# A graph attention kernel: order of gathers, selections and distance squares within a step

## The edit

TensorE now makes all the source gathers of a step (for g+2) at its head, ahead of the turn, where the second stood at the end of the step; the edge products and q then end the step. VectorE moves the selection of the second tile from before the messages of the next step to behind the first one's, and in a step the order is: score, select tile 0 of g+2, messages, one-hot for tile 0 of g+3, select tile 1 of g+2, one-hot for tile 1 of g+3. ScalarE squares all eight distances right behind the exponential, ahead of its copy of the turned rows, and makes the one-hot of the destinations between that copy and the copy of k and v. The number and sizes of all operations in the loop stay.

```diff
--- before.py
+++ after.py
@@ -768,8 +768,8 @@
 
                         last = isinstance(g, int) and g + 1 == G
                         ahead = pe_tiles(g + 2, (j + 2) % SLOTS)
-                        for k in range(ahead)[0:1]:
-                            gather_x(first_q(i, j + 2), parity_of(odd, j + 2, 0))
+                        for k in range(ahead):
+                            gather_x(first_q(i, j + 2) + k, parity_of(odd, j + 2, k))
                         turned = pe_tiles(g + 1, (j + 1) % SLOTS)
                         if turned:
                             turn_x(g + 1, i, j + 1)
@@ -780,8 +780,6 @@
                         if not last:
                             multiply_edges(g + 1, i + (j + 1) // SLOTS, (j + 1) % SLOTS)
                             fetch_q(g + 1, i + (j + 1) // SLOTS, (j + 1) % SLOTS)
-                        for k in range(ahead)[1:2]:
-                            gather_x(first_q(i, j + 2) + 1, parity_of(odd, j + 2, 1))
 
                     pe.wait_ge(xg_padded, 1)
                     multiply_edges(0, 0, 0)
@@ -842,20 +840,19 @@
                             make_onehot_t(g + 2, i2, slot2)
                         act.wait_ge(score_clipped, g + 1)
                         act.activation(p_ps[j % 2][:, 0:n], score_c[j % 2][:, 0:n], ACT.Exp).then_inc(exp_made, 1)
+                        if ahead:
+                            square_distances(g + 2, 0, T)
                         if turned:
                             act.wait_ge(x_turned, g - (PE_FROM - 2))
                             act.copy(xg_t_sb[:, :], turn_bank[:, 0, :]).then_inc(x_turned_kept, 1)
                         if ahead:
-                            square_distances(g + 2, 0, T // 2)
+                            make_onehot(g + 2, slot2)
                         if turned:
                             act.wait_ge(kv_projected, first_q(i, j + 1) + turned)
                             if not (isinstance(g, int) and g + 1 < SLOTS):
                                 act.wait_ge(msg_made, g - SLOTS + 2)
                             act.copy(kv[:, (j + 1) % SLOTS, T - turned:T, :], turn_sum[:, 0:turned, 3, :])\
                                .then_inc(pe_kv_made, 1)
-                        if ahead:
-                            square_distances(g + 2, T // 2, T)
-                            make_onehot(g + 2, slot2)
 
                     for g in range(2):
                         make_onehot_t(g, 0, g)
@@ -945,23 +942,26 @@
                         dve.wait_ge(score_summed, g + 1)
                         dve.tensor_scalar(score_c[slot % 2][:, 0:n * H], score[slot % 2][:, 0:n * H], -CLIP, CLIP,
                                           ALU.max, ALU.min).then_inc(score_clipped, 1)
-                        if pe_tiles(g + 1, (j + 1) % SLOTS) == 2:
-                            select_x(g + 1, i, j + 1, 1, odd)
-                        if pe_tiles(g + 2, (j + 2) % SLOTS) == 2:
-                            make_src_onehot(g + 2, i, j + 2, 1, odd)
+                        ahead = pe_tiles(g + 2, (j + 2) % SLOTS)
+                        farther = pe_tiles(g + 3, (j + 3) % SLOTS)
+                        if ahead:
+                            select_x(g + 2, i, j + 2, 0, odd)
                         dve.wait_ge(exp_made, g + 1)
                         dve.tensor_tensor(msg[:, slot % 2, 0:n, :].rearrange("p t (h d) -> p t h d", d=D),
                                           kv[:, slot, 0:n, F:2 * F].rearrange("p t (h d) -> p t h d", d=D),
                                           p_ps[slot % 2][:, 0:n * H].rearrange("p (t h) -> p t h", h=H)
                                           .unsqueeze(3).to_broadcast([P, n, H, D]),
                                           ALU.mult).then_inc(msg_made, 1)
-                        if pe_tiles(g + 2, (j + 2) % SLOTS):
-                            select_x(g + 2, i, j + 2, 0, odd)
-                        if pe_tiles(g + 3, (j + 3) % SLOTS):
+                        if farther:
                             make_src_onehot(g + 3, i, j + 3, 0, odd)
+                        if ahead == 2:
+                            select_x(g + 2, i, j + 2, 1, odd)
+                        if farther == 2:
+                            make_src_onehot(g + 3, i, j + 3, 1, odd)
 
                     dve.memset(xg_sb[:, :, 1, :], 0.0).then_inc(xg_padded, 1)
-                    make_src_onehot(PE_FROM, 0, PE_FROM, 0, 0)
+                    for k in range(PE_OF[PE_FROM % SLOTS]):
+                        make_src_onehot(PE_FROM, 0, PE_FROM, k, 0)
                     for g in range(SLOTS):
                         step(g, 0, g, 0)
                     with dve.Fori(0, (ITERS - 2) // 2) as two:
```

## The computation

```python
N, H, D = 6250, 4, 16
Qh = (x @ Wq.T + bq).reshape(N, H, D)
Kh = (x @ Wk.T + bk).reshape(N, H, D)
Vh = (x @ Wv.T + bv).reshape(N, H, D)
Ee = (edge_attr @ We.T + be).reshape(-1, H, D)
score = (Kh[src] * Qh[dst] * (1.0 / np.sqrt(D)) * Ee).sum(-1)
score = jnp.exp(jnp.clip(score, -5.0, 5.0))
msg = Vh[src] * score[..., None]
wV = jax.ops.segment_sum(msg, dst, num_segments=N)
x = _layernorm(x + wV.reshape(N, H * D), axis=-1)
```

## The kernel as it stood

| what | value |
|---|---|
| time, median of 3 runs | 1643.55 us (1643.26 to 1644.42) |
| the profiled execution | 1644.59 us, span 1642.8 us |
| TensorE matmuls busy | 1567.1 us (95%) |
| VectorE busy | 1430.1 us (87%) |
| ScalarE busy | 931.1 us (57%) |
| GpSimd busy | 1218.2 us (74%), and 382.3 us of issue before its gathers |
| ScalarE's copy of the turned rows (L847) | 265 ns each |
| kq (L931) waits for gathered rows, all of the span | 74.5 us |
| of these after 1590 us | 12.0 us in 3 waits |

### Its profile

How to read it: one execution, slowest core, us unless ns; L and a number is a source line. 1 busy time by engine, 2 the same in 40 slices (tenths; PEclk the granted TensorE clock), 3 DMA queues, 4 the chain that set the end, 5 groups by cost and what they waited for, 6 DMA issues and landing times. The chain is left out here.

```text
span 1642.8 us, 58065 instructions
## 1 busy us (share of the span) xinstructions
PE 1567.1 (95%) x18046; PEld 1407.6 (86%) x18046; DVE 1430.1 (87%) x2542; ACT 931.1 (57%) x2857; POOL 1218.2 (74%) x1298
## 2 busy tenths in 40 slices
PE   6599999999999999999999999999999999999993
PEld 6599898898888888888888888888888888888883
DVE  6598998998988898889888989889888889988985
ACT  3555655655655655655555555555555565565562
POOL 6677777777777777777777777777777777777774
PEclk8799999999999999999999999999999999999995
DMA  9755555555555555555555555555555555555541
GB/s 300 170 148 142 140 146 141 144 144 141 141 146 141 137 138 150 140 136 144 144 139 140 145 141 139 138 145 142 141 138 145 143 138 138 150 140 137 148 115 61
DMA packets 197529, 236.36 MB, mean 144 GB/s; under 512 B 95864, under 2 KB 122592, under 8 KB 197312
## 3 DMA queue, kind: packets, MB, share of 16 engines
q1 hardware_dynamic: 156992, 152.99, 33.0%
q0 software_dynamic: 40512, 83.05, 22.1%
HBM read 228.46 MB, written 7.40 MB: 144 GB/s over the span
## 5 line engine op out<-in xcount | busy, mean ns | idle before, releaser
L293 POOL DMA_INDIRECT kv<-kv_table,idx x1266 | 1200.3, 948 | 393.8 <-issue 382.3
L744 PE MATMUL xg_bank<-x_hi,src_onehot 128*128 128x448 f32 x2422 | 903.6, 373 | 7.3 <-DVE src_onehot L882 0.9
L745 PE MATMUL xg_bank<-x_lo,src_onehot 128*128 128x448 f32 x2422 | 882.8, 364 | 0.0
L744 PEld LDWEIGHTS xg_bank<-x_hi,src_onehot 128*128 128x128 f32 x2422 | 454.6, 188 | 53.9 <-issue 12.0
L745 PEld LDWEIGHTS xg_bank<-x_lo,src_onehot 128*128 128x128 f32 x2422 | 455.2, 188 | 32.7
L821 ACT ACTIVATE distance<-iota_w,dst_neg 128x64 f32<-128x64 f32 x1612 | 429.0, 341 | 0.0
L882 DVE TENSOR_TENSOR src_onehot<-r_row,xg_bank 128x896 fp32r<-128x896 f32 x346 | 372.8, 1078 | 0.0
L894 DVE SCALAR_TENSOR_TENSOR x_sel<-iota_v,src_block,xg_bank 128x448 f32<-128x448 f32 x346 | 234.5, 678 | 62.5 <-PE xg_bank L745 55.6
L847 ACT COPY xg_t_sb<-turn_sum 128x128 f32<-128x128 f32 x198 | 52.6, 265 | 362.9 <-PE turn_sum L754 354.4
L900 DVE TENSOR_REDUCE xg_sb<-x_sel 128x64 f32<-128x448 f32 x346 | 214.5, 620 | 11.9
L704 PE MATMUL edge_ps<-we_sb,attr_sb 64*128 64x64 f32 x3224 | 215.0, 269 | 0.0
(11 more groups left out here) (113 smaller groups left out, 961.4 us busy)
## 6 DMA issues: line engine op xcount, KB each, us to landing
attr_sb<-attr SPq DMA_DIRECT2D x201, 256.0 KB
dst_row<-dst_rows SPq DMA_DIRECT2D x402, 128.0 KB
kv<-kv_table,idx POOLq DMA_INDIRECT x1266
r_row<-r_table SPq DMA_DIRECT2D x148, 128.0 KB
q_win<-q_table SPq DMA_DIRECT2D x404, 24.0 KB
idx<-src_tab SPq DMA_DIRECT2D x206, 4.0 KB, 4.0
r_row<-r_table SPq DMA_DIRECT2D x50, 64.0 KB
kv_table<-kv_stage SPq DMA_DIRECT2D x7, 448.0 KB, 6.0
```

What stands on the lines that cost most here:

```text
L293: pool.indirect_dma_start(out=kv[:, slot, t, :], out_offset=None, in_=kv_table, in_offset=bass.IndirectOffsetOnAxis(ap=idx[:, slot, t:t + ...
L744: pe.matmul(xg, src_onehot[:, parity, u, :], x_hi[:, u, :], start=(u == 0), stop=False)
L745: mm = pe.matmul(xg, src_onehot[:, parity, u, :], x_lo[:, u, :], start=False, stop=(u == U - 1))
```

## Timing with the edit

The kernel now needs 2.5% more time.

| | before | after |
|---|---|---|
| time, median | 1644.02 us (1643.16 to 1645.09) | 1685.34 us (1683.12 to 1689.49) |
| profiled execution | 1644.59 us, span 1642.8 us | 1689.31 us, span 1687.5 us |
| ratio, 95% interval | | 1.0254 (1.0243 to 1.0264) |

What follows compares the result with a forecast made beforehand. GpSimd's gathers bound the loop at 31.2 us per four steps; after, TensorE waiting for ScalarE, 30.5 plus 1.6, about 32.1. Over 198 steps 52 us later, less 12 absorbed, about 40 net: 1682 us, range 1655 to 1693.

Steps and rivals of the forecast that it cites:

- The cause: ScalarE's eight squares ahead of its copy delay the projection in the one-gather step: 1.6 us per four steps, about 40 us net.
- The bound before: Loop before: GpSimd's 25 gathers set the time at 31.2 us per four steps; TensorE and VectorE need 30.5.
- The size of the stall: One-gather step: projection at 5.3 to 5.4 us, next step at 7.1 instead of 5.5; four steps 32.1 us.
- The tail: Last steps: their 12 us of waits for gathered rows are absorbed, turning 52 us later into about 40 net.
- The way to no change: One-gather step: squares do not delay the copy, VectorE's first one-hot holds it, 6.2 us; 1643.5 us in all; same 0.14.

## Review

### Why the prediction was right, and which terms missed

**The cause, as forecast.** The prediction was slower by about 40 us: ScalarE's eight distance squares, put ahead of its copy of the turned rows, delay TensorE's projection in the one step of four that has a single gather. Measured: 1685.34 us against 1644.02, 41 us, for 1682 forecast. The trace after shows the projection waiting 1.18 us for that copy in such a step, 45 such waits in the span with 55.5 us in all, where there were 0.5 us. With ScalarE's order put back alone, the ratio to the kernel before falls from 1.0254 to 1.0052; with ScalarE's order as the only change, it is 1.0165. By an estimate from these rows the step is 1.26 us longer in 49.5 turns, 62 us; 27 of them TensorE had in hand, as it needs 30.67 us per four steps where GpSimd needs 31.2; four falls of TensorE's clock add 7. That gives 42 us.

**The bound before: right.** It was said that GpSimd's 25 gathers per four steps, 31.2 us, set the time and that TensorE, busy 95%, with VectorE needs only 30.5. With one gather of the 25 left out the kernel before took 1618.88 us instead of 1644.28, and the four steps 30.67 us. The 30.5 had been read from the first 270 us; over 32 turns the chain needs 0.17 more. So the change had no time to win anywhere. With the same gather left out of the changed kernel no time came back (1699.45 us beside 1647.06): the bound had moved to TensorE waiting for ScalarE.

**The size of the stall: overrated.** The short step was put at 7.1 us, from an exponential 2.84 us after the first gather and a projection at 5.3 to 5.4. Measured: exponential 2.67 us after the gather (805.13 - 802.46), projection at 5.0, step 6.74. The 2.84 had been read in a step with two gathers, where VectorE still finished a one-hot and started its kq 0.31 us after the first; in the kernel before, the one-gather step shows 2.60 (818.96 - 816.36). After the change VectorE is idle there and starts kq 0.13 us after the gather. The stall was thus 1.26 us instead of 1.6, and the four steps 31.89 us instead of 32.1.

**The tail: overrated the other way.** It was said that 12 us of waits for gathered rows at the end would be absorbed. The kq of step 198, the fourth from the last, began at 1645.42 us, 48.9 later than before (forecast 52), but the rest of the kernel still took 42.1 us against 46.3: only 4 us were absorbed. No more than 6 could be: with one gather of 25 left out of the kernel before, none of these four kq waits for gathered rows, and from the first of them at 1576.64 us to the end at 1616.82 it still takes 40.2 us; with ScalarE's order put back alone it takes 40.2 too. So the other engines' own work would have filled half of the 12 us anyway; in both kernels TensorE does it at its lower clock (granted 0.50 from 1610 us before, from 1650 us after). The 1.9 us between 42.1 and 40.2 are one more wait for the copy, of 1.90 us. The timeline after:

```profile
1643.45 0.23 PE L762 MATMUL turn_sum<-b_kv,ones 64*128 64x128 bf16 x2 [1.38 <-ACT xg_t_sb L847]
...
1650.26 0.29 PE L762 MATMUL turn_sum<-b_kv,ones 64*128 64x128 bf16 x1 [1.90 <-ACT xg_t_sb L847]
...
1653.70 0.69 DVE L928 TENSOR_TENSOR kq<-kv,edge_ps 128x512 f32<-128x512 f32 x1 [4.84 <-PE edge_ps L719]
```

The step of 198 came 3 us sooner than forecast and the tail absorbed 8 us less, so the profiled executions are 44.7 us apart where 40 was forecast, and the medians 41. That the sum came so near is partly luck.

**The clock: a term that was missing.** The sum had no term for TensorE's clock. Some 7 us of the profiled execution come from four short falls of TensorE's granted clock inside the loop, 1.6 to 1.7 us each (next but one section). With them the chain nearly adds up: the first kq at 58.66 us, 49.5 times 31.89 us and four falls give 1643.8 us for the kq of step 198, measured 1645.42.

**The way to no change: wrong by 9 us.** It was said that without the delay of the copy, the short step would be held only by the first one-hot that VectorE makes for TensorE's next gather, at 6.2 us, four steps would stay near 31.1 and the time at 1643.5. With ScalarE's order put back the short step was 6.29 us, nearly as said, with a wait of 0.73 us for the one-hot; but the four steps were 31.41 (30.67 and the 0.73, nearly), so the time was 1656.01 us beside 1647.06. Two things were over GpSimd's pace, not one, and the second hid behind the first: with ScalarE's order put back and the one-hot moved ahead of the selection in that step as well, the time was 1643.45 us beside 1644.28. With four of the eight squares ahead of the copy and four behind it the changed kernel took 1658.90 us beside 1647.06, and four steps again 31.41: the one-hot then holds the step.

### What to carry to other kernels

Where steps of a loop differ, check a reordering in the shortest one: work placed ahead of a hand-over (here ScalarE's copy, which TensorE waits for) hides behind two gathers (5.8 us) and not behind one (2.9 us). Read first which engine's issue rate sets the pace, as busy shares hid it here (GpSimd 74%, TensorE 95%), and how far the next chain is from it, 0.5 us per four steps: that is all the room that a reordering of the other engines had here before it cost time, and there was nothing for it to win. When one culprit is removed and the time comes back only in part, look for a second wait in the same step before blaming the rest.

### What the runs showed of the hardware

TensorE's clock fell inside a loop in which its matmuls showed as busy 95% of the time or more (59.2 of 62 us at least, in stretches of 62 us from 100 to 1588 us). In the kernel after, the 20 us from 1120 us had a granted clock of 0.91, a mix of the two levels of 2.4 and 1.2 GHz. Before the fall TensorE had stood still for 1.31 us waiting for the copy. The timeline after:

```profile
1125.54 0.36 PE L744 MATMUL xg_bank<-x_hi,src_onehot 128*128 128x448 f32 x1
...
1128.15 0.23 PE L762 MATMUL turn_sum<-b_kv,ones 64*128 64x128 bf16 x2 [1.31 <-ACT xg_t_sb L847]
...
1129.88 0.59 PE L744 MATMUL xg_bank<-x_hi,src_onehot 128*128 128x448 f32 x1
...
1132.88 0.58 PE L744 MATMUL xg_bank<-x_hi,src_onehot 128*128 128x448 f32 x1
1133.58 0.36 PE L744 MATMUL xg_bank<-x_hi,src_onehot 128*128 128x448 f32 x1
```

Five pairs of matmuls took 3.70 us (1129.88 to 1133.58) where five pairs at the higher level take 2.0 to 2.1: 1.6 to 1.7 us lost. A wait of 1.2 to 1.4 us recurs every four steps, and the clock fell after four of them, of 1.36, 1.33, 1.31 and 1.27 us. With ScalarE's order as the only change the waits were 1.0 to 1.2 us long, and it fell once, after one of 1.16 us (0.91 in the 20 us from 900 us); with one gather of 25 left out of the changed kernel nearly all were 1.3 to 1.4 us long, and it fell eight times. The Trainium skill, page "TensorE: Matmul & The Clock Gate", section "HAM oscillation — how this bites in real kernels", describes a kernel in which every one of the repeated waits for data sends the clock back to its lower level, with slow matmuls after it. This trace agrees that slow matmuls follow a wait, and differs in how often: only four of these shorter waits were followed by them. In the kernel before, and with ScalarE's order put back, where the wait of 0.73 us for the one-hot is left, no fall shows between 100 and 1600 us. What decides after which wait it falls was not tried.
